# Reciprocal of the attention denominators kept in its PSUM bank

### Which function is being tuned?

```python
q = jax.nn.softmax(be * q, axis=-1)
k = jax.nn.softmax(be * k, axis=-1)
kv = jnp.cumsum(jnp.einsum('zsD,zsd->zsDd', k, v), axis=1)
kn = jnp.cumsum(k, axis=1)
num = jnp.einsum('zsD,zsDd->zsd', q, kv)
den = jnp.sum(q * kn, axis=-1, keepdims=True)
out = num / den
...
return out @ Wo.T + bo
```

### Which lines change?

The reciprocal is written over its own input in the PSUM bank, and the multiply reads its second operand there; the tile `p4` goes. The bank is now free only when the multiply has read it, so the next chunk's denominator matmul waits on the multiply's semaphore (`attn_ready`) where it waited on that of the reciprocal (`rden_ready`).

```diff
-        (s_q, s_qn, s_k, s_kn, kv, kvn, c_kv, c_kvn, c_k, c_kn, p1, p2, p3, p4, attn) = (
-            two() for _ in range(15))
+        (s_q, s_qn, s_k, s_kn, kv, kvn, c_kv, c_kvn, c_k, c_kn, p1, p2, p3, attn) = (
+            two() for _ in range(14))
...
             def invert(b, tc):
                 c = 2 * b + tc
                 dve.wait_ge(den_done, c + 1)
-                nc.vector.reciprocal(p4[:, tc, :], ps[:, DEN_BANK, :]).then_inc(rden_ready, 1)
+                nc.vector.reciprocal(ps[:, DEN_BANK, :], ps[:, DEN_BANK, :]).then_inc(rden_ready, 1)
 
             def divide(b, tc):
                 c = 2 * b + tc
                 dve.wait_ge(num_step, 3 * c + 3)
                 wait(dve, y_done[1], c - 1)
                 dve.wait_ge(rden_ready, c + 1)
-                nc.vector.tensor_tensor(attn[:, tc, :], p1[:, tc, :], p4[:, tc, :], ALU.mult).then_inc(attn_ready, 1)
+                nc.vector.tensor_tensor(attn[:, tc, :], p1[:, tc, :], ps[:, DEN_BANK, :], ALU.mult).then_inc(attn_ready, 1)
...
             def pair_sums(b, tc):
 
                 c = 2 * b + tc
                 pe.wait_ge(den_step, c + 1)
-                wait(pe, rden_ready, c)
+                wait(pe, attn_ready, c)
                 nc.tensor.matmul(ps[:, DEN_BANK, :], pair[:, :], p3[:, tc, :], start=True, stop=True
                                  ).then_inc(den_done, 1)
```

### Where does the old version spend its time?

How to read it: one execution, slowest core, us unless ns; L and a number is a source line. 1 busy time by engine, 2 the same in 40 slices (tenths; PEclk the granted TensorE clock), 3 DMA queues, 4 the chain that set the end, 5 groups by cost and what they waited for, 6 DMA issues and landing times.

```text
span 815.7 us, 17855 instructions
## 1 busy us (share of the span) xinstructions
PE 802.3 (98%) x7076; PEld 278.7 (34%) x7076; DVE 749.8 (92%) x913; ACT 683.7 (84%) x1258; POOL 188.0 (23%) x197
## 2 busy tenths in 40 slices
PE   8999999999999999999999999999999999999998
PEld 5554442222222222222222222222222223355665
DVE  7959989999999999999999999999999995799976
ACT  3764359999999999999999999999999997857762
POOL 2645641000010010001001000100010021198667
PEclk9999999999999999999999999999999999999999
DMA  5265230212240323223131421313041111102001
GB/s 146 55 139 112 58 77 2 45 32 52 54 89 3 78 60 58 52 44 84 19 77 37 81 51 31 84 33 77 22 97 36 20 57 51 42 28 65 26 18 35
DMA packets 38028, 45.43 MB, mean 56 GB/s; under 512 B 14580, under 2 KB 27124, under 8 KB 36408
## 3 DMA queue, kind: packets, MB, share of 16 engines
q1 hardware_dynamic: 36792, 42.25, 22.7%
q10 hardware_dynamic: 1152, 2.04, 0.8%
HBM read 26.15 MB, written 13.63 MB: 49 GB/s over the span
## 4 chain that ended last, share of the span: by engine, by line
PE 87%; DVE 6%; ACT 5%; issue 1%; DMA 1%; SPq 0%; DVEq 0%; ACTq 0%
PE ps L1412 34%; PE ps L1395 31%; PE ps L1240 9%; PE ps L1372 4%; DVE negmax L1040 3%; PE ps L1252 3%; PE ps L1514 2%; PE ps L1337 1%; ACT probs L906 1%; DVE probs L986 1%; ACT qa L874 1%; DVE stats L971 1%; PE ps L1229 1%; PE ps L1522 1%; DMA xres<-_attn_hidden_states_dram 1%
## 5 line engine op out<-in xcount | busy, mean ns | idle before, releaser
L1040 DVE TENSOR_REDUCE negmax<-ps 128x1 f32<-128x1024 f32 x512 | 585.3, 1211 | 29.0 <-PE ps L1372 28.9
L906 ACT ACTIVATE probs<-ps 128x512 f32<-128x512 f32 x1024 | 548.1, 597 | 30.5 <-PE ps L1395 9.4
L1412 PE MATMUL ps<-probs,v_st 128*32 128x256 f32 x4096 | 327.0, 391 | 1.2 <-ACT probs L906 1.1
L1395 PE MATMUL ps<-qb,kb 50*128 50x512 bf16 x1024 | 311.1, 381 | 0.0
L1372 PE MATMUL ps<-ka,qa 48*128 48x512 bf16 x978 | 300.7, 381 | 1.3 <-DVE negmax L1040 1.1
L1412 PEld LDWEIGHTS ps<-probs,v_st 128*32 128x32 f32 x4096 | 80.7, 108 | 212.1 <-ACT probs L906 203.1
L1395 PEld LDWEIGHTS ps<-qb,kb 50*128 50x128 bf16 x1024 | 65.0, 93 | 214.2 <-ACT probs L906 190.5
L383 POOL CAST nm_parts<-nm_turned 128x32 bf16<-128x32 f32 x30 | 6.9, 229 | 479.6 <-DVE nm_turned L1049 479.5
L1240 PE MATMUL ps<-xnT,wT 128*128 128x512 f32 x192 | 93.6, 613 | 2.4 <-ACT probs L794 1.4
L1372 PEld LDWEIGHTS ps<-ka,qa 48*128 48x128 bf16 x978 | 59.6, 93 | 23.9 <-issue 13.7
L1240 PEld LDWEIGHTS ps<-xnT,wT 128*128 128x128 f32 x192 | 32.7, 189 | 45.1 <-issue 25.0
(11 more groups left out here) (113 smaller groups left out, 486.8 us busy)
## 6 DMA issues: line engine op xcount, KB each, us to landing
qa<-q_near SPq DMA_DIRECT2D x16, 256.0 KB, 4.1
qb<-q_near SPq DMA_DIRECT2D x16, 256.0 KB, 4.3
v_st<-arena SPq DMA_DIRECT2D x16, 256.0 KB, 4.0
qb<-nm_parts SPq DMA_DIRECT2D x256, 1.0 KB, 1.7
c_scr<-ctx_raw SPq DMA_DIRECT2D x16, 256.0 KB, 2.0
xres<-_attn_hidden_states_dram SPq DMA_DIRECT2D x8, 256.0 KB, 7.6
qa<-q_far SPq DMA_DIRECT2D x16, 128.0 KB, 4.2
qb<-q_far SPq DMA_DIRECT2D x16, 128.0 KB, 4.4
```

Of the source, the lines that this page charges most:

```text
L906: nc.scalar.activation(probs[:, g % 2, k, :], ps[:, b_bank(g, k), :], ACT.Exp).then_inc(exp_done, 1)
L1040: nc.vector.tensor_reduce(negmax[:, par, h // (HPG // 2), h % (HPG // 2), tt:tt + 1], ps[:, lo:hi + 1, :], AX.XY, ALU.max, negate=True).th ...
L1395: nc.tensor.matmul(ps[:, b_bank(g, k), :], kb[rows, par, kt * P:(kt + 1) * P], qb[rows, par, 4 * slot + k, :], start=True, stop=True).then ...
L1412: last = nc.tensor.matmul(ps[32 * q:32 * q + 32, ctx_bank[u], cols], v_st[:, par, kt, slot, :], probs[:, g % 2, q, cols], start=(u_g == 0 ...
```

### How fast was the old version?

| what | value |
|---|---|
| median of three runs | 817.36 us (817.23 to 817.39) |
| the profiled execution's own time | 817.54 us |
| its span in the profile | 815.7 us |
| TensorE busy | 802.3 us, 98% |
| VectorE busy | 749.8 us, 92% |
| ScalarE busy | 683.7 us, 84% |
| GpSimd busy | 188.0 us, 23% |
| reciprocals (L1158), 8 | 26.7 us, mean 3338 ns |
| multiplies (L1165), 8 | 692 ns shortest, 1541 ns median, 1743 ns longest |
| chain of waits that ended last | PE 87%, DVE 6%, ACT 5% |

### Faster or slower?

Change in run time: +0.15%.

The changed kernel takes 818.56 us (median, 818.39 to 818.79) against 817.36 us: 1.20 us more, ratio 1.0015 with a 95% interval of 1.0009 to 1.0021. The slowest of 21 executions of the kernel before took 817.72 us, less than the fastest of the changed kernel. The profiled execution took 818.61 us, with a span of 816.7 us.

What follows compares the result with a forecast made beforehand. TensorE was taken to bound the second layer. Stalls of 0.7 us in chunk 1 and 0.4 us in chunk 7 sum to 1.1 us, VectorE's savings counting about nothing: 818.4 us, 8 times in 10 between 817.2 and 819.3.

Steps and rivals of the forecast that it cites:

- TensorE bounds the second layer.: Second layer: the denominator matmul is on the chain of waits, VectorE is not, and nothing later on TensorE has slack.
- The multiply shortens to about 0.7 us, and that is worth nothing.: VectorE, second layer: each multiply takes about 0.7 us, saving up to 1 us off the chain, worth about nothing.
- 0.7 us lost in chunk 1.: Chunk 1: the denominator matmul's weight load must wait from 722.67 until about 723.35, so TensorE loses 0.7 us.
- 0.4 us lost in chunk 7.: Chunk 7: the matmul starts at 803.35 instead of 802.92, with some 0.2 us to restart, so TensorE loses 0.4 us.
- No stall in the other chunks.: Chunks 3, 5 and the even ones have room; in chunk 5 the multiply ends at 777.42, weight load at 777.71.
- The strongest way to the other side: Batch changes: shorter multiplies bring TensorE's next batch forward, some 0.6 us in each of three, about 815.6 us; faster by over 0.2%: 0.06.

### Why was the prediction right?

It said 818.4 us, with no other cost than two stalls of TensorE; measured were 818.56 us. The main cause of the 1.20 us is the later release of the one denominator bank: TensorE's denominator matmul in chunks 1 and 7 must wait until VectorE's multiply of the chunk before has read the bank, and loses 0.81 and 0.45 us. With those two matmuls moved behind the next gate and up matmuls the changed kernel took 817.20 us, the kernel before on the same chip 817.16 us.

- **TensorE bounds the second layer.** Right for the kernel before. Both stalls went through to the end, since nothing behind them on TensorE had slack: the changed kernel ran 0.55 us behind the kernel before at the gate matmuls of chunk 1 and still 0.54 us behind at those in front of the stall of chunk 7. But the new wait also puts VectorE on the chain of waits, up to each of the two stalls: from 700 us on its scans and reciprocals are 15.8% of the chain, where before they were not on it at all. A shorter reciprocal of chunk 0 or 6 should therefore count now, up to the length of the stall; no run tried it.
- **The multiply shortens to about 0.7 us, and that is worth nothing.** Right wherever TensorE doesn't wait for the multiply. All eight take 687 to 689 ns where they took 692 to 1743 ns, and VectorE is 4.7 us less busy with reciprocals and multiplies together. With the stalls removed, and the matmuls in the same order, the kernel with PSUM operands took 817.20 us and the one without 817.28 us. Part of the time that VectorE saves it now spends waiting: VectorE's waits for the denominator matmul grew from 1.8 us once to 3.6 us in two places.
- **0.7 us lost in chunk 1.** A little small: 0.81 us. The sum took the time from the old weight load to the end of the multiply and added nothing for starting again, though it did so for chunk 7. In the changed kernel the multiply began at 722.42 and lasted 0.69 us, the matmul began at 723.26, 0.15 us after its end, and behind the wait the matmul's two records take 1.10 us where they took 1.02 us.
- **0.4 us lost in chunk 7.** Right: 0.45 us. The sum allowed some 0.2 us for starting again, a guess; the rows of the changed kernel give 0.14 us from the end of the multiply to the matmul and 0.08 us that the matmul takes longer. With the matmul of chunk 1 alone moved behind the next gate and up matmuls, so that only this stall was left, the kernel took 817.56 us, 0.40 us above the kernel before.
- **No stall in the other chunks.** Right: TensorE waited for the multiply twice, in chunks 1 and 7. In the other five at least 1.3 us of other work on TensorE lie between the end of the multiply and the matmul (least in chunk 5: 777.37 and 778.67).
- **The strongest way to the other side**, in which a relieved VectorE and GpSimd bring TensorE's next batch forward, did not happen. VectorE did come to the scans of the second batch 0.97 us earlier (736.15 against 737.12), but the gate matmuls at that batch change waited 0.56 us for ScalarE, as before (0.57 us). In the chain of waits this work of ScalarE begins when TensorE's own matmuls end (L1477, then L923), so an earlier VectorE doesn't bring it forward. Nor are there three such waits to win: the kernel before has this one at two of the three batch changes, 0.57 us each, and none at the third.

Two effects of the change partly cancel. The sum held both without naming it, since it let the multiply of chunk 6 end after 0.69 us. With the new wait alone, and the reciprocal still written to SBUF, the kernel took 819.28 us, 2.12 us more than before. There the multiply of chunk 6 keeps its 1.67 us and TensorE loses 1.42 us in chunk 7. In the changed kernel it takes 0.69 us and TensorE loses 0.45 us. So the PSUM operand is worth about 1 us, but only against a cost that the same change makes.

The new wait can't simply be dropped: it keeps the next matmul from writing over reciprocals that the multiply has still to read. In the kernel before, where nothing hung on it, the matmul of chunk 1 did start (722.78) while the multiply of chunk 0 was at work (722.66 to 723.35). The Trainium skill, "PSUM — Partial Sum Buffer", section "PSUM bank collisions raise a hardware error", asks for PSUM to be guarded by semaphores bank by bank, since engines that touch one bank at the same time collide. No run here has such an overlap, and the kernel without the wait wasn't tried.

### What carries over to other kernels?

When a value moves from a tile of its own into the buffer it was computed from, look at who writes that buffer next: it now waits for the last reader of the value, and if that writer is the engine that bounds the kernel, the wait is the price. What the other engines save pays it back only where it shortens that wait. Take the gap between the new release and the old start chunk by chunk; here two of the seven handovers had none. Independent work put in front of the waiting instruction pays for it: 1.72 us of gate and up matmuls ahead of it hid both stalls. Even then the change only came out level, 817.20 against 817.16 us, since the time that it saves on VectorE is then off the chain of waits.

### What did the runs show of the hardware?

In these traces a multiply of VectorE with two SBUF operands takes turns with GpSimd's elementwise instructions, which read SBUF too. In the timeline of the kernel before, chunk 2:

```profile
748.14 2.50 POOL L671 TENSOR_TENSOR arena<-probs 128x512 f32<-128x512 f32 x2
...
749.52 1.67 DVE L1165 TENSOR_TENSOR arena<-arena 128x512 f32<-128x512 f32 x1
750.60 2.95 POOL L731 TENSOR_TENSOR arena<-arena 128x512 f32<-128x512 f32 x2
```

The multiply's 1.67 us end at 751.19, 0.55 us after GpSimd's first two instructions end at 748.14 + 2.50 = 750.64, as if it had only worked from there; the next two of GpSimd take 2.95 us. Five of the eight multiplies are long (1.43 to 1.74 us), and each of the five ends 0.55 us after the GpSimd instruction beside which it started. The multiply of chunk 0 had GpSimd beside it too and still took 0.69 us: it started only 0.14 us before the first of two GpSimd instructions ended, and here the pair is the longer one:

```profile
721.53 2.96 POOL L671 TENSOR_TENSOR arena<-probs 128x512 f32<-128x512 f32 x2
...
722.66 0.69 DVE L1165 TENSOR_TENSOR arena<-arena 128x512 f32<-128x512 f32 x1
```

In the changed kernel, with one operand in PSUM, the multiply of chunk 1 lies wholly inside the first of two instructions of GpSimd, and neither engine is longer for it:

```profile
727.55 2.50 POOL L671 TENSOR_TENSOR arena<-probs 128x512 f32<-128x512 f32 x2
...
727.98 0.69 DVE L1165 TENSOR_TENSOR arena<-arena,ps 128x512 f32<-128x512 f32 x1
```

The Trainium skill, "GPSIMD Engine Reference", section "1. Specifications", says that GpSimd shares its SBUF interfaces with VectorE and that instructions of VectorE with two SBUF inputs contend there. The traces agree, and add the size: up to 1.05 us (1743 against 692 ns) on a multiply of 128x512, and 0.45 us (2.95 against 2.50 us) on the GpSimd instructions beside it. An operand in PSUM costs the multiply nothing here: 688 ns against 692 ns at best from SBUF.
